# Two cross attentions in a two-layer decoder: another order of the work of a pair, and fewer unread matmuls

**Profile.** How to read it: one execution, slowest core, us unless ns; L and a number is a source line. 1 busy time by engine, 2 the same in 40 slices (tenths; PEclk the granted TensorE clock), 3 DMA queues, 4 the chain that set the end, 5 groups by cost and what they waited for, 6 DMA issues and landing times. The chain is left out here.

```text
span 4395.6 us, 79049 instructions
## 1 busy us (share of the span) xinstructions
PE 3786.5 (86%) x26645; PEld 2601.0 (59%) x26646; DVE 2196.9 (50%) x3687; ACT 1791.6 (41%) x3254; POOL 1357.4 (31%) x2365
## 2 busy tenths in 40 slices
PE   5888788888886596999999999999989999998675
PEld 3566455555576363566666666666656666667664
DVE  6878466666624644443444444344345555552212
ACT  2444355555521011555554555555334444441110
POOL 1222223322200242222222222222156666660123
PEclk8877799999988555999999999999889999998887
DMA  1000111221111235000000000000012111112134
GB/s 49 0 0 0 45 51 49 54 54 49 47 37 59 52 96 156 1 0 0 0 0 0 0 0 0 0 0 0 1 44 53 53 49 49 53 47 74 38 128 128
DMA packets 126594, 166.61 MB, mean 38 GB/s; under 512 B 26274, under 2 KB 87342, under 8 KB 126496
## 3 DMA queue, kind: packets, MB, share of 16 engines
q1 hardware_dynamic: 117776, 145.50, 11.5%
q0 software_dynamic: 8720, 19.81, 1.6%
HBM read 67.05 MB, written 27.00 MB: 21 GB/s over the span
## 5 line engine op out<-in xcount | busy, mean ns | idle before, releaser
L2016 PE MATMUL d_ps_chunk<-d_w_qkv,d_xT 128*128 128x512 f32 x1536 | 714.2, 599 | 0.6 <-ACT d_xT L2099 0.6
L2218 DVE TENSOR_REDUCE d_ss<-d_sq 128x4 f32<-128x512 f32 x256 | 175.4, 685 | 766.3 <-ACT d_sq L2120 766.3
L2016 PEld LDWEIGHTS d_ps_chunk<-d_w_qkv,d_xT 128*128 128x128 f32 x1536 | 276.0, 191 | 258.1 <-issue 251.4
L1132 POOL TENSOR_SCALAR_AFFINE_SELECT e_pT<-e_pT 128x128 f32<-128x128 f32 (+1 forms) x1024 | 353.4, 381 | 231.4 <-ACT e_pT L1046 213.2
L2180 POOL TENSOR_SCALAR d_ms<-d_ss 128x4 f32<-128x4 f32 x256 | 49.4, 193 | 996.2 <-DVE d_qk L2226 625.0
L1046 ACT ACTIVATE b_pT<-b_ps_sT 128x1024 f32<-128x1024 f32 x256 | 261.7, 1022 | 217.5 <-PE b_ps_sT L942 217.5
L1209 DVE TENSOR_REDUCE b_mx<-b_ps_scores 128x4 fp32r<-128x1024 f32 x256 | 309.0, 1222 | 44.3 <-PE b_ps_scores L924 35.0
L1046 ACT ACTIVATE e_pT<-e_ps_sT 128x768 f32<-128x768 f32 x256 | 206.8, 808 | 299.5 <-PE e_ps_sT L942 296.1
L2116 ACT ACTIVATE d_raw<-d_ps_chunk 128x512 f32<-128x512 f32 x256 | 152.9, 597 | 426.3 <-PE d_ps_chunk L2016 425.8
L1209 DVE TENSOR_REDUCE e_mx<-e_ps_scores 128x4 fp32r<-128x768 f32 x256 | 242.4, 957 | 160.0 <-PE e_ps_scores L924 156.5
L2056 PEld LDWEIGHTS d_ps_heads<-d_pn,d_vv 64*128 64x128 f32 x2048 | 246.7, 195 | 98.5 <-issue 73.3
(11 more groups left out here) (309 smaller groups left out, 7616.6 us busy)
## 6 DMA issues: line engine op xcount, KB each, us to landing
b_qk<-b_parts SPq DMA_DIRECT2D x384, 64.0 KB, 2.1
e_qk<-e_parts SPq DMA_DIRECT2D x384, 64.0 KB, 2.1
e_w_gu<-in_moe_w_gu SPq DMA_DIRECT2D x32, 352.0 KB
moe_rows<-s_rows SPq DMA_DIRECT2D x64, 128.0 KB, 2.0
d_w_qkv<-in_L1a_w_qkv SPq DMA_DIRECT2D x12, 512.0 KB, 8.8
e_w_gu<-in_moe_w_gu SPq DMA_DIRECT2D x8, 768.0 KB
e_w_down<-in_moe_w_down SPq DMA_DIRECT2D x32, 176.0 KB
x_rows<-in_x SPq DMA_DIRECT2D x8, 512.0 KB, 7.4
```

The costliest lines, as they stand in the source:

```text
L1132: cut = pool.affine_select(cols, cols, [[0, 2], [step, count]], ALU.is_ge, 0.0, base=64 if (half, first) == (0, 0) else 0, channel_multipl ...
L2016: mm = pe.matmul(ps_chunk[c % 2][:, :], xT[q.parity][:, k, :], w_qkv[:, k, c * CHUNK:(c + 1) * CHUNK], start=(k == 0), stop=(k == 1))
L2218: dve.tensor_reduce(ss[c % 2][:, :], sq[c % 2][:, :, :], AX.X, ALU.add).then_inc(ss_ready, 1)
```

**Starting point.**

- median of 3 runs: 4392.63 us (4388.7 to 4405.25)
- the profiled execution's own time, its span: 4397.24 us, 4395.6 us
- PE, PEld busy: 3786.5 us (86%), 2601.0 us (59%)
- DVE, ACT, POOL busy: 2196.9 us (50%), 1791.6 us (41%), 1357.4 us (31%)
- exponentials of stage b, `b_pT` (ACT, 256): 261.7 us, mean 1022 ns
- maxima of stage b, `b_mx` (DVE, 256): 309.0 us, mean 1222 ns
- exponentials of stage e, `e_pT` (ACT, 256): 206.8 us, mean 808 ns
- band cuts of stage e, `e_pT` (POOL, 1024): 353.4 us, mean 381 ns

**Reference program.**

```python
# layer 0: x is (64, 64, 256), normalised; c is the context of the same shape
q = rope(Wq @ x + bq); k = rope(Wk @ c + bk); v = Wv @ c + bv     # per batch, 64 x 256
scores = einsum('bhqd,bhkd->bhqk', q, k) / sqrt(8)                # 256 x 256 per batch and head
out = einsum('bhqk,bhkd->bhqd', softmax(scores), v)
x = x + (Wo @ out + bo)

# layer 1: q, k, v all of the normalised x; only |q - k| <= 64 is attended to
scores = where(abs(i - j) <= 64, q k^T / sqrt(8), -max)
o = (softmax(scores) v) w_out^T + b_out
x = x + (w_ct^T @ (relu(o) * c) + b_ct)
```

**Modification.** Five things change, in both stages. `project`/`project_v` are issued ahead of `values` in a step, and DVE takes `projected` ahead of `keep_outputs`. The value projection moves from u = 0 to u = 3. `output` moves from u = 3 of the next pair to u = 1 of the pair after that, and with it `divide`, `residual`, `relu` and `gate`; `gate_output` moves from u = 1 to u = 3. The logarithm and the exponential of the denominators stand in different steps (u = 1 and u = 2), on 128 partitions x 256 where they had 32 x 1024, which needs four transfers for each gather and each spread where there was one. The two unread matmuls before `queries_and_maxima` go, and of the two before `scores_T` one is left in the steps with u > 0.

```diff
@@ xattn_orders
-        if u == 0 and p + 1 < PAIRS:
-            small += [("V", p + 1)]
...
+        if u == 3 and p + 1 < PAIRS:
+            small += [("V", p + 1)]
...
-        if u == 3 and p >= 1:
-            out += [("Y", p - 1)]
-        if second and u == 1 and p >= 2:
+        if u == 1 and p >= 2:
+            out += [("Y", p - 2)]
+        if second and u == 3 and p >= 2:
             out += [("Z", p - 2)]
@@ feature_attention_stage
-        den = sb("den", [P // 4, UNITS, E])
+        den = sb("den", [P, E])
...
@@ SP: gather_denominators, spread_reciprocals, body
-                sp.dma_start(den[:, :, :], every_fourth_row(raw[v][:, :, :], 1)).then_inc(den_loaded, 16)
+                for u in range(UNITS):
+                    sp.dma_start(den[ROW * u:ROW * u + ROW, :], every_fourth_row(raw[v][:, u, :], 1))\
+                      .then_inc(den_loaded, 16)
...
-                sp.dma_start(every_fourth_row(rec_rows[:, :, :], 0), rec[:, :, :]).then_inc(rec_loaded, 16)
+                for u in range(UNITS):
+                    sp.dma_start(every_fourth_row(rec_rows[:, u, :], 0), rec[ROW * u:ROW * u + ROW, :])\
+                      .then_inc(rec_loaded, 16)
...
-                            move_operands(c, at + 1, (0, 1))
+                            move_operands(c, at + 1, range(UNITS))
                         spread_reciprocals(c, at - 1)
-                        if not (is_last(c) and at == 1):
-                            move_operands(c, at + 1, (2, 3))
@@ PE: queries_and_maxima, body
-                keep_warm(ps_small, 2)
...
-                    keep_warm(ps_sT[:, 0, :], 2)
+                    keep_warm(ps_sT[:, 0, :], 2 if u == 0 else 1)
                     scores_T(c, j, 0)
-                    if not (is_first(c) and j == 0):
-                        values(c, j - 1)
-                    if u == 0 and not (is_last(c) and at == 1):
+                    if u == 3 and not (is_last(c) and at == 1):
                         project_v(c, at + 1)
                     if u == 1 and not is_last(c):
                         project(c, "Pk", at + 2)
                     if u == 2 and not is_last(c):
                         project(c, "Pq", at + 2)
+                    if not (is_first(c) and j == 0):
+                        values(c, j - 1)
...
-                    if u == 3 and not (is_first(c) and at == 0):
-                        output(c, at - 1)
-                    if second and u == 1 and not is_first(c):
+                    if u == 1 and not is_first(c):
+                        output(c, at - 2)
+                    if second and u == 3 and not is_first(c):
                         gate_output(c, at - 2)
@@ ACT: body
-                    if u == 0 and not (is_last(c) and at == 1):
+                    if u == 3 and not (is_last(c) and at == 1):
                         keep_v(c, at + 1)
                     if u == 1 and not (is_first(c) and at == 0):
+                        logarithms(c, at - 1)
+                    if u == 2 and not (is_first(c) and at == 0):
                         reciprocals(c, at - 1)
                     exps(c, j, 1)
-                    if second and u == 3 and not (is_first(c) and at == 0):
-                        relu(c, at - 1)
+                    if second and u == 1 and not is_first(c):
+                        relu(c, at - 2)
@@ POOL: body
+                    if not second and u == 0 and not is_first(c):
+                        divide(pool, c, at - 2)
...
-                    if not second and u == 2 and not (is_first(c) and at == 0):
-                        divide(pool, c, at - 1)
...
-                    if second and u == 3 and not (is_first(c) and at == 0):
-                        gate(c, at - 1)
+                    if second and u == 1 and not is_first(c):
+                        gate(c, at - 2)
@@ DVE: body
-                    if not (is_first(c) and j == 0):
-                        keep_outputs(c, j - 1)
                     if u == 1 and not is_last(c):
                         projected(c, "Pk", at + 2)
                     if u == 2 and not is_last(c):
                         projected(c, "Pq", at + 2)
-                    if second and u == 3 and not (is_first(c) and at == 0):
-                        divide(dve, c, at - 1)
+                    if not (is_first(c) and j == 0):
+                        keep_outputs(c, j - 1)
+                    if second and u == 0 and not is_first(c):
+                        divide(dve, c, at - 2)
...
-                    if not second and u == 3 and not (is_first(c) and at == 0):
-                        residual(c, at - 1)
-                    if second and u == 1 and not is_first(c):
+                    if not second and u == 1 and not is_first(c):
+                        residual(c, at - 2)
+                    if second and u == 3 and not is_first(c):
                         residual(c, at - 2)
```

More of the change, by code:

```diff
@@ L635, in xattn_orders @@
             out += [("O", g - 1)]
-        if u == 3 and p >= 1:
-            out += [("Y", p - 1)]
-        if second and u == 1 and p >= 2:
+        if u == 1 and p >= 2:
+            out += [("Y", p - 2)]
+        if second and u == 3 and p >= 2:
             out += [("Z", p - 2)]
     out += [("O", STEPS - 1)]
-    if second:
-        out += [("Z", PAIRS - 2)]
-    out += [("Y", PAIRS - 1)] + [("Z", PAIRS - 1)] * second
+    for p in (PAIRS - 2, PAIRS - 1):
+        out += [("Y", p)] + [("Z", p)] * second
     return [{item: n for n, item in enumerate(order)} for order in (scores, small, out)]
@@ L720, in feature_attention_stage @@
         raw = [sb(f"raw{v}", [P, UNITS, E]) for v in two]
-        den = sb("den", [P // 4, UNITS, E])
-        lnden = sb("lnden", [P // 4, UNITS, E])
-        rec = sb("rec", [P // 4, UNITS, E])
+        den = sb("den", [P, E])
+        lnden = sb("lnden", [P, E])
+        rec = sb("rec", [P, E])
         rec_rows = sb("rec_rows", [P, UNITS, E])
@@ L771, in divide @@
             pair, v = c.body * 2 + at, at % 2
-            eng.wait_ge(rec_loaded, 16 * pair + 16)
+            eng.wait_ge(rec_loaded, 64 * pair + 64)
             if not (is_first(c) and at == 0):
@@ L826, in body @@
                         if not (is_last(c) and at == 1):
-                            move_operands(c, at + 1, (0, 1))
+                            move_operands(c, at + 1, range(UNITS))
                         spread_reciprocals(c, at - 1)
-                        if not (is_last(c) and at == 1):
-                            move_operands(c, at + 1, (2, 3))
-                    if second and not (is_first(c) and at == 0) and not (is_last(c) and at == 1):
-                        waits_apart(sp, core.passed, (gated_ready, c.body * 2 + at))
-                        next_context(c, at + 1)
+                    if second and not is_first(c):
+                        waits_apart(sp, core.passed, (gated_ready, c.body * 2 + at - 1))
+                        next_context(c, at)
             move_operands(Clock(orders, 0), 0, range(UNITS))
@@ L840, in _ @@
             spread_reciprocals(final, 1)
-            sp.wait_ge(rec_loaded, 16 * PAIRS)
+            sp.wait_ge(rec_loaded, 64 * PAIRS)
         @block.tensor
@@ L1018, in _ @@
             values(final, BODY - 1)
[L1019 to L1023, removed]
+            for at in two:
+                output(final, at)
+                if second:
+                    gate_output(final, at)
         @block.scalar
@@ L1047, in exps, with logarithms @@
                                scale=X_SCALE).then_inc(exp_ready, 1)
+            def logarithms(c, at):
+                act.wait_ge(den_loaded, 64 * (c.body * 2 + at) + 64)
+                act.activation(lnden[:, :], den[:, :], ACT.Ln).then_inc(ln_ready, 1)
             def reciprocals(c, at):
                 pair = c.body * 2 + at
-                act.wait_ge(den_loaded, 16 * pair + 16)
-                act.activation(lnden[:, :, :], den[:, :, :], ACT.Ln).then_inc(ln_ready, 1)
-                wait(act, rec_loaded, 16 * pair)
+                wait(act, rec_loaded, 64 * pair)
                 act.wait_ge(ln_ready, pair + 1)
-                act.activation(rec[:, :, :], lnden[:, :, :], ACT.Exp, scale=-1.0).then_inc(rec_ready, 1)
+                act.activation(rec[:, :], lnden[:, :], ACT.Exp, scale=-1.0).then_inc(rec_ready, 1)
             def relu(c, at):
@@ L1081, in _ @@
             final = Clock(orders, PAIRS // 2 - 1)
+            if second:
+                relu(final, 0)
+            logarithms(final, 1)
             reciprocals(final, 1)
@@ L1157, in _ @@
             final = Clock(orders, PAIRS // 2 - 1)
[L1158 to L1161, removed]
+            for at in two:
+                if second:
+                    gate(final, at)
+                else:
+                    divide(pool, final, at)
         @block.vector
@@ L1263, in _ @@
             keep_outputs(final, BODY - 1)
[L1264 to L1267, removed]
+            for at in two:
```

(3 more changed lines are left out.)

**Predicted.** PE was taken to set the period in both stages, 22.6 and 22.8 us a pair. Gains of 3.3 (stage b) and 2.8 us (stage e) over 32 pairs made 195 us: 4392.6 to 4198 us, range 4120 to 4300.

**Outcome.** The edit saved 3.7% of the run time.

The kernel takes 4233.64 us (4231.34 to 4235.47), before 4392.63 us: 0.9631 of the time, 95% interval 0.960 to 0.9663. 159.0 us went; 195 had been forecast, and the range held the result. The profiled spans differ by 4395.6 - 4229.4 = 166.2 us.

A forecast was written before the change was run, and what follows sets the result against it.

The forecast's parts named there:

- Unread matmuls: Both stages, on PE: leaving out eleven of sixteen a pair saves their whole time, 2.5 us a pair.
- Waits: PE stops waiting for DVE and POOL: 2.4 us a pair in stage b, 1.0 us in stage e.
- the charges: Losses set against the gains per pair: 1.2 and 0.4 us in stage b, 0.4 and 0.3 us in stage e.
- What is given back: Losses, the first in stage b: DVE does the residual before its maxima, charged with 1.2 us a pair.
- The denominators that come later by four transfers in place of one: Both stages: four transfers instead of one delay the denominators, charged with 0.4 us a pair in each.
- The band cuts: Stage e: they load POOL for 66%, more when the period shrinks, charged with 0.3 us a pair.
- The clock: Rival: granted clock falls from 0.98 to about 0.75 with fewer matmuls, kernel near 4440 us; slower by over 0.5%: 0.07.

**Why the prediction was right in the sum and wrong in its terms.**

**The main cause.** The kernel became faster because of the new order (stage b is the cross attention of layer 0, stage e that of layer 1; each works 32 pairs). With the order changed and all unread matmuls kept it took 4270.07 us, 123 of the 159 us. Leaving out unread matmuls added the last 36 us, and only on top of the new order: alone it made the kernel 145 us slower (4538.05 us). Both halves of the order pay. With only the key and query projections ahead of the values the kernel took 4331.88 us (63 us less than before), and with the rest of the order without that 4335.03 us (60 us less, with runs from 4311.57 to 4352.27). That the two add up to the whole is partly luck, for by stage they don't: alone they took 43.3 and 15.0 us off stage b, together 79.5; alone 13.2 and 42.2 us off stage e, together 45.8. The rest of the order is itself three things, the later output product, the moved value projection and the logarithms' new places and shape; which of them pays was not tested.

**Unread matmuls: the forecast counted the time of the eleven that go, 2.5 us a pair, whole in each stage because they stand in PE's order.** This step failed. On top of the new order, leaving them out was worth (684.8 - 622.8) / 32 = 1.9 us a pair in stage e, and cost (667.4 - 644.2) / 32 = 0.7 us in stage b. In both stages some of them had lain over a wait that came out when they went: in stage e PE's waits, as the profile lists them, rose from 0.2 to 17.8 us, which is the 0.6 us a pair that is missing there; in stage b its wait for DVE rose from 8.7 to 30.8 us. And in stage b the granted clock fell without them from 1.00 to 0.88, which took back some 59 us (an estimate from pairs of 19.0 us where the clock was full; a pair with the low clock in a part of it took 22.4 us). That is 1.8 us a pair, for which the sum had no term. Without it stage b would have gained some 3.6 us a pair, near the 3.3 that were forecast. With three matmuls a pair put back in stage b the kernel took 4206.60 us, 27 us less than without.

**Waits: with the projections ahead of the values and the output product two steps later, PE was to stop waiting for DVE and POOL, 2.4 us a pair in stage b and 1.0 us in stage e.** The mechanism was right. In stage b PE had stood for 37.9 us for POOL's quotient, 34.2 us for DVE and 8.0 us for ACT; with the order alone 8.7 us for DVE were left of these. In stage e it had stood for 50.2 us for the band cuts and the quotient, and 0.2 us of waits were left with the order alone. Less the charges, the forecast gave the order 0.8 us a pair in stage b and 0.3 in stage e. It measured (723.7 - 644.2) / 32 = 2.5 and (730.6 - 684.8) / 32 = 1.4 us.

**What is given back.** The forecast charged 1.2 us a pair in stage b because DVE does the residual before it empties a projection. PE stood 1.1 us in each of 28 such waits of the kernel after, so there the charge was nearly right; while the unread matmuls were there it was only 0.3 us. (Order first and matmuls second, as counted here, this wait falls to the matmuls; the forecast had it with the order.) The denominators that come later by four transfers in place of one, charged with 0.4 us a pair on PE, made ACT wait 23.8 us for the transfer in stage b and 33.3 us in stage e (5.0 and 4.7 before), but little of it shows on PE, whose waits for ACT's exponentials at the transposed scores were 7.4 us in all of stage b (3.7 before) and 0.4 us in stage e. The band cuts, charged with 0.3 us a pair in stage e, gave PE a wait of 7.4 us in place of 25.7. So the order was credited with too little, (0.8 + 0.3) x 32 = 35 us where it gave 123, and the matmuls with too much, 160 us where they gave 36. The two errors have opposite signs; that the sum of 195 us came near 159, inside the range, is luck.

**The clock.** It had been named as the strongest way to the other side, at about 0.75 and 4440 us, but stood in the sum at nothing. (The 4440 us don't follow from the one price given, 17.5 us of PE a pair that become 23: taken as whole pairs, 23 in place of 22.6 and 22.8 us make 19 us in all, some 4412 us.) It did fall, to 0.88 and in stage b alone. What the forecast missed is that order and unread matmuls act on it together. The same cut gave 0.71 and 0.81 in the two stages of the old order, and 0.88 and 1.00 in the new one.

**What stays open.** Neither the sum of PE's waits nor the number of unread matmuls orders the clocks of all runs. With all unread matmuls in place stage b had a granted clock of 0.99 before, with 84 us of listed waits; of 1.00 with only the projections ahead of the values, with 43 us; and of 0.93 with the rest of the order without that, with 42 us. Without eleven of sixteen it had 0.88 in the kernel after, with 43.5 us, and 0.92 with DVE's moments (the statistics of a finished tile) moved two steps on, with 46.1 us. What decides the clock between these was not settled.

**What to carry to other kernels.**

Take waits out of TensorE's order before taking out the unread matmuls that fill it. The same cut cost 145 us in the old order with its waits, and gained 36 us in the new one. Price such a matmul stage by stage, by the granted clock of that stage. In stage b three of them a pair should have stayed: the kernel was 27 us faster with them. When an engine's work is moved to another step, look at what else that engine has to empty in the step behind it: with DVE's moments moved by two steps the kernel took 4200.78 us, 33 us less.

**What the runs showed of the hardware that had not been expected.**

That TensorE's clock turns on so little: 352 matmuls fewer in a stage of 32 pairs moved the granted clock from 1.00 to 0.88 in one stage and left it at 1.00 in the other. And it was low with short waits: in the kernel with fewer unread matmuls and the old order, PE's longest listed wait in stage b was 2.0 us and the granted clock 0.71; right behind a wait of 2.02 us two unread matmuls took 1.22 us, in place of 0.73. The Trainium skill, page "TensorE: Matmul & The Clock Gate", section "A second HAM failure mode: psum-queue depth-cycling", tells of a bf16 kernel, cycling through PSUM banks, whose TensorE "micro-idles between MM groups" so often that the clock swings between its two levels. Stage b of the kernel after agrees in the swing: windows of 21 us had granted clocks between 0.50 and 1.00 while PE's longest steady wait was 1.1 us. That its waits have the cause that the page names, no run here shows.
